# A pairwise bilinear kernel on one core: W loaded packed over 128 partitions and spread by copies inside SBUF

## The chip, the cores and the metric

The kernel runs on one core of one Trainium2 chip. The metric is device time in microseconds for one execution; lower is better. The engines are named as in the profile: PE is TensorE, DVE is VectorE, ACT is ScalarE, POOL is GpSimd, SP is SyncE, which here only issues DMAs. PEld is the weight load of TensorE.

## What is computed

The input `r_x` holds 2048 samples of 26 fields with 32 values each. For each of the 325 pairs (i, j), i < j, the reference computes a bilinear product:

```
I, J = np.triu_indices(26, k=1)          # 325 pairs
v_i = x[:, I, :]
v_j = x[:, J, :]
t = einsum('bpd,ped->bpe', v_i, W) + b   # W: 325 x 32 x 32, b: 325 x 32
return t * v_j                           # 2048 x 325 x 32, fp32
```

The output is 85.2 MB, the input x 6.8 MB, and W has 325 x 32 = 10400 columns of 32 values.

## The kernel before, in words

**Tiles.** The 2048 samples are 16 tiles of 128, one sample per partition. A tile's output is 128 x 10400 values, in one of two buffers (`out_sb[t % 2]`). Four buffers hold x (`x_sb`), two the turned x (`x_stack`).

**Products in four parts.** For exactness each fp32 number is split in a high part in fp32r and a low part that is left over. The 32 values of field i are put four times side by side as high, low, high, low (`x_parts`: ACT writes the high ones in `x_high`, L257, POOL or in tile 0 DVE the low ones in `x_low`, L202 and L340). TensorE turns this 128 x 128 block against an identity (`turn`, L427) into a bank in PSUM, and ACT empties four such blocks at once into `x_stack` (`x_empty`, L265). W stands against it in `W_stack`, four groups of 32 partitions: two with the high part of W, two with the low part. One matmul over 128 rows so sums all four partial products (`products`, L443). The bias is a matmul of its own (`bias`, L435) from `bias_rows`, which is filled by three DMAs from SBUF to SBUF (L165).

**Units.** The 10400 columns are cut into 11 units of at most 1024 columns (two fields i each, the last unit fields 19 to 24), each in one of three PSUM slots. After its products a unit is multiplied by x_j out of PSUM: by DVE (`multiply`, L355), or for units 1, 5 and 8 by POOL (L212) after ACT has copied the slot to SBUF (`copy`, L273). In tile 0 `FIRST_GPS` says that only unit 8 is POOL's.

**W at the start.** W comes from HBM four times over, so that all 128 partitions hold it: 128 x 10400 fp32 into `W_raw`, which is the memory of `out_sb[1]`, in six loads on ACT's queue (L239). Then, in 12 steps, ACT writes the high part for all partitions (`w_high`, L246), and DVE overwrites partitions 64 to 127 by the low part (`w_low`, L345). Steps 0 and 1 are the halves of unit 0, each later step one unit. In tile 0 TensorE waits ahead of a unit's products for its step (L480), and DVE runs the low parts between the multiplies.

**Order.** All orders are written out by hand. SP's queue carries x, b, the bias copies and then for every tile its stores in the order of `STORES` (three per tile; `FIRST` and `LAST` cut tile 0 and tile 15 finer, L70 to L72) and the x load of four tiles on. A store waits on `vec_done` and `gps_done` for its unit; it can hold several fields, and names the unit after which all of them are done. `TURNS` groups the fields for turning, `PIECES` the fields for splitting x, and `FIRST_TURNS` and `USUAL_TURNS` say how many turns TensorE does ahead of each unit's products: with them 25 turns of the next tile are done when a tile begins.

Of the kernel before, what the change touches and what calls it, by code (L numbers as in the profile page):

```python
# [32 lines left out]
def pairwise_bilinear_kernel(nc: bass.Bass, x: bass.AP, W: bass.AP, b: bass.AP, out: bass.AP):  # L33
# [17 lines left out]

    FIRST_GPS = (8,)
# [7 lines left out]
    PIECES = [(5, 13), (0, 5), (13, 19), (19, F - 1)]  # L60
# [16 lines left out]
    FIRST_TURNS = [4, 4, 4, 3, 2, 0, 5, 5, 5, 5, 5]  # L77
# [3 lines left out]
    def stores_of(t):  # L81
        return FIRST if t == 0 else LAST if t == TILES - 1 else STORES
# [16 lines left out]
    with ctx:  # L99
# [83 lines left out]
        def _(pool):  # L183
# [50 lines left out]

        @block.scalar
        def _(act):
            for c, (lo, hi) in enumerate(W_LOADS):
# [42 lines left out]
            x_empty(0, 1)  # L280
# [11 lines left out]
            w_high(6)
            x_high(1, 0)
            w_high(7)
            x_high(1, 1)
            w_high(8)
            x_high(1, 2)
            w_high(9)
# [7 lines left out]
            copy(0, 8)
            x_high(2, 0)
            x_empty(1, 4)
            x_high(2, 1)
            x_empty(1, 5)  # L310
            x_empty(1, 6)
            x_high(2, 2)
            x_high(2, 3)
# [202 lines left out]
```

## Time and profile before

| | |
|---|---|
| time, median of 3 runs | 270.67 us (270.65 to 270.98) |
| the profiled execution, its own time | 270.85 us |
| its span, first to last instruction | 269.1 us |
| busy: PE, PEld | 213.1 us (79%), 170.4 us (63%) |
| busy: DVE, ACT, POOL | 171.6 us (64%), 140.8 us (52%), 181.7 us (68%) |
| DMA | 97.69 MB, mean 363 GB/s over the span |
| of it HBM read, written | 12.18 MB, 85.20 MB |
| shares of the chain that ended last | DMA 36%, PE 36%, DVE 8%, issue 5%, POOL 3% |

Busy time is the time in which an engine ran an instruction. The DMA share is the mean busy share of the core's 16 DMA engines; a share near 1 means that all of them had work throughout. The share can exceed 1 a little in a short window. The granted clock is given as a share of 2.4 GHz; 0.5 is the lower level, 1.2 GHz. The chain is the sequence of waits followed back from the last instruction.

### The profile page before, as it was taken

Reading aid. Unit: us, or ns where it says so; the run is one execution under the profiler, and the core shown is the slowest. Engines: PE = TensorE matmul, PEld = TensorE weight load, DVE = VectorE, ACT = ScalarE, POOL = GpSimd, SP = SyncE. Lnnn points to the kernel's source line nnn. Section 1 sums busy time; section 2 is a strip of 40 time slices with the busy share of each in tenths; the row PEclk is TensorE's granted clock in tenths of the full one; section 3 lists DMA queues with packets and bytes.
Section 4 is the critical chain, followed back from the end, with each engine's and each line's share of the span. In section 5 each row is a group of like instructions: output and inputs, shape, how many; then the busy total and the mean of one; then the engine's idle time right before and its main releaser. Section 6 shows DMA issues by size and latency. Waiting matters only on the chain.

```text
span 269.1 us, 3834 instructions
## 1 busy us (share of the span) xinstructions
PE 213.1 (79%) x1284; PEld 170.4 (63%) x1308; DVE 171.6 (64%) x331; ACT 140.8 (52%) x235; POOL 181.7 (68%) x161
## 2 busy tenths in 40 slices
PE   7219667999999997979797988989797979997000
PEld 2107346788888785868586877878686868875000
DVE  3605999478777685767658584858576667788000
ACT  4506856475666755656473828383746566433000
POOL 5000537498989896979696978797878787768000
PEclk9757998699999999999999999999999999999555
DMA  7992353809999999999999999999999999999991
GB/s 248 424 382 85 117 231 137 295 1 429 362 438 416 428 423 432 418 447 401 447 402 450 394 443 400 448 399 446 395 445 401 430 411 386 418 456 404 413 374 45
DMA packets 12888, 97.69 MB, mean 363 GB/s; under 512 B 1861, under 2 KB 2373, under 8 KB 8773
## 3 DMA queue, kind: packets, MB, share of 16 engines
q1 hardware_dynamic: 12005, 92.13, 82.8%
q10 hardware_dynamic: 864, 5.33, 4.9%
q8 instruction: 10, 0.16, 0.2%
q14 instruction: 9, 0.07, 0.1%
HBM read 12.18 MB, written 85.20 MB: 362 GB/s over the span
## 4 chain that ended last, share of the span: by engine, by line
DMA 36%; PE 36%; DVE 8%; issue 5%; POOL 3%; ACT 2%; SPq 1%; POOLq 1%
DMA x_sb<-in_r_x_dram 31%; PE slot L443 16%; PE slot L435 13%; PE turned L427 7%; DVE out_sb L355 4%; DMA bias_rows<-b_parts 4%; DVE W_stack L345 3%; POOL out_sb L212 3%; DMA b_sb<-in_L_rec_b_dram 2%; ACT x_stack L265 1%; POOLq L99 1%; SPq L165 1%; SPq L174 0%; POOL x_parts L202 0%; ACT t_sb L273 0%
## 5 line engine op out<-in xcount | busy, mean ns | idle before, releaser
L355 DVE TENSOR_TENSOR out_sb<-slot,x_sb 128x544 f32<-128x544 f32 (+19 forms) x308 | 153.3, 555 | 70.4 <-PE slot L443 67.1
L443 PE MATMUL slot<-W_stack,x_stack 128*128 128x512 f32 (+15 forms) x560 | 143.1, 367 | 4.7 <-DVE W_stack L345 4.7
L212 POOL TENSOR_TENSOR out_sb<-t_sb,x_sb 128x768 f32<-128x768 f32 (+2 forms) x92 | 117.0, 1296 | 36.4 <-issue 18.8
L427 PE MATMUL turned<-ident_r,x_parts 128*128 128x128 f32 x400 | 106.7, 330 | 18.5 <-ACT x_stack L265 14.0
L435 PE MATMUL slot<-bias_rows,ones 128*128 128x512 bf16 (+1 forms) x312 | 108.3, 389 | 9.9 <-DMA bias_rows<-b_parts 8.5
L443 PEld LDWEIGHTS slot<-W_stack,x_stack 128*128 128x128 f32 x560 | 99.1, 197 | 17.8 <-issue 3.2
L427 PEld LDWEIGHTS turned<-ident_r,x_parts 128*128 128x128 f32 x400 | 78.6, 201 | 24.1 <-ACT x_stack L265 17.0
L265 ACT ACTIVATE x_stack<-turned 128x512 fp32r<-128x512 f32 (+1 forms) x112 | 59.7, 547 | 47.5 <-PE turned L427 47.2
L202 POOL TENSOR_TENSOR x_parts<-x_sb,x_parts 128x384 fp32r<-128x384 f32 (+2 forms) x60 | 63.7, 1075 | 30.1 <-ACT x_parts L257 30.0
L273 ACT ACTIVATE t_sb<-slot 128x1024 f32<-128x1024 f32 x46 | 47.2, 1026 | 31.2 <-PE slot L443 31.2
L435 PEld LDWEIGHTS slot<-bias_rows,ones 128*128 128x128 bf16 x336 | 31.9, 98 | 31.1 <-issue 9.8
L257 ACT ACTIVATE x_parts<-x_sb 128x512 fp32r<-128x512 f32 (+1 forms) x64 | 34.0, 532 | 23.1 <-DMA x_sb<-in_r_x_dram 23.1
L345 DVE TENSOR_TENSOR W_stack<-out_sb,W_stack 64x1024 fp32r<-64x1024 f32 (+2 forms) x12 | 13.8, 1157 | 1.7 <-ACT W_stack L246 1.4
L246 ACT ACTIVATE W_stack<-out_sb 128x1024 fp32r<-128x1024 f32 (+2 forms) x12 | 10.9, 916 | 0.0
L406 PE MATMUL slot<-warm 128*128 128x512 bf16 x12 | 5.3, 632 | 1.3 <-DVE warm L332 1.3
L406 PEld LDWEIGHTS slot<-warm 128*128 128x128 bf16 x12 | 1.6, 144 | 4.0 <-issue 2.8
L257 ACT ACT_TABLE_LOAD x1 | 1.3, 1283 | 4.0 <-issue 4.0
L340 DVE TENSOR_TENSOR x_parts<-x_sb,x_parts 128x384 fp32r<-128x384 f32 (+2 forms) x4 | 2.3, 574 | 0.9 <-ACT x_parts L257 0.9
L362 DVE CAST b_parts<-b_sb 112x96 bf16<-112x96 f32 x1 | 0.2, 210 | 3.1 <-DMA b_sb<-in_L_rec_b_dram 3.1
L191 POOL TENSOR_SCALAR_AFFINE_SELECT ones<-ones 128x896 bf16<-128x896 bf16 x1 | 1.0, 979 | 0.1
L194 POOL TENSOR_SCALAR_AFFINE_SELECT ones<-ones 128x896 bf16<-128x896 bf16 x1 | 1.0, 979 | 0.1
L332 DVE MEMSET warm<- 128x256 f32 x1 | 0.3, 272 | 0.9 <-PEq L495 0.9
(12 smaller groups left out, 3.6 us busy)
## 6 DMA issues: line engine op xcount, KB each, us to landing
out_dram<-out_sb SPq DMA_DIRECT2D x14, 2816.0 KB, 14.8
out_dram<-out_sb SPq DMA_DIRECT2D x14, 1504.0 KB, 14.9
out_dram<-out_sb SPq DMA_DIRECT2D x14, 880.0 KB, 17.1
x_sb<-in_r_x_dram SPq DMA_DIRECT2D x16, 416.0 KB, 15.6
out_dram<-out_sb SPq DMA_DIRECT2D x2, 784.0 KB, 9.9
out_sb<-in_L_rec_W_dram ACTq DMA_DIRECT2D x1, 1536.0 KB, 13.1
out_dram<-out_sb SPq DMA_DIRECT2D x2, 720.0 KB, 7.2
out_sb<-in_L_rec_W_dram ACTq DMA_DIRECT2D x1, 1360.0 KB, 16.9
```

The source lines that it names most:

```text
L202: nc.gpsimd.tensor_tensor(low, src, high.bitcast(fp32), ALU.subtract).then_inc(low_done, 1)
L212: last = nc.gpsimd.tensor_tensor(out_sb[t % 2][:, a:a + w], t_sb[n % 2][:, at:at + w], x_sb[t % RING][:, i + 1:F, :].rearrange("p f d -> p ...
L246: nc.scalar.activation(W_stack[:, a:z], W_raw[:, a:z], ACT.Copy).then_inc(w_high_done, 1)
L257: nc.scalar.activation(high, src, ACT.Copy).then_inc(high_done, 1)
L265: nc.scalar.activation(x_stack[t % 2][:, at:at + n], turned[(t * NT + c) % T_BANKS][:, 0:n], ACT.Copy).then_inc(x_stacked, 1)
L273: nc.scalar.activation(t_sb[n % 2][:, 0:w], slot[(t * NU + u) % SLOTS][:, 0:w], ACT.Copy).then_inc(copied, 1)
L345: nc.vector.tensor_tensor(W_stack[P // 2:P, a:z], W_raw[P // 2:P, a:z], W_stack[P // 2:P, a:z].bitcast(fp32), ALU.subtract).then_inc(w_low ...
L355: last = nc.vector.tensor_tensor(out_sb[t % 2][:, a:a + w], slot[(t * NU + u) % SLOTS][:, at:at + w], x_sb[t % RING][:, i + 1:F, :].rearra ...
L406: nc.tensor.matmul(slot[0][:, 0:BANK], warm[:, 0:P], warm[:, :], start=True, stop=True)
L427: done = nc.tensor.matmul(turned[j % T_BANKS][:, at:at + P], x_parts[t % 2][:, i, :, :].rearrange("p r d -> p (r d)"), ident_r[:, :], star ...
L435: nc.tensor.matmul(slot[(t * NU + u) % SLOTS][:, lo:hi], ones[:, n // 3, :], bias_rows[:, at:at + hi - lo], start=True, stop=False)
L443: done = nc.tensor.matmul(slot[(t * NU + u) % SLOTS][:, a:z], x_stack[t % 2][:, place[i] * P:(place[i] + 1) * P], W_stack[:, unit_at[u] + ...
```

## The change

The first two units of W (2048 columns, `SPREAD`) are loaded four times over as before. The other 8352 columns are loaded once: cut into four quarters of 2088 columns (`PACKED`), with quarter c on the 32 partitions from 32c. ACT writes the high part of the packed block and DVE its low part, each in two halves, into free columns of `W_raw`. Then 16 DMAs from SBUF to SBUF copy for each quarter the high part to partition groups 0 and 1 of `W_stack` and the low part to groups 2 and 3. TensorE waits in tile 0 for the quarters that a unit needs (`blocks_of`); DVE and POOL wait for all copies ahead of tile 1, as its output overwrites `W_raw`.

With it go changes of order: b and the first load of W are issued by ACT, all other loads by SP; units 1 and 5 of tile 0 are POOL's as well; `PIECES` begins with fields 7 to 11; four turns stand at the start and 16 turns of the next tile are ahead when a tile begins; the order of splitting and emptying x on ACT and POOL moves accordingly, and `x_high` waits for the turns of its own fields only; tile 1 is stored in the nine pieces of `LAST`.

```diff
+SPREAD = 4 * BANK
+PACKED = (COLS - SPREAD) * D // P
...
-    FIRST_GPS = (8,)
+    FIRST_GPS = (1, 5, 8)
...
-    PIECES = [(5, 13), (0, 5), (13, 19), (19, F - 1)]
+    PIECES = [(7, 12), (0, 7), (12, 19), (19, F - 1)]
...
-    W_STEPS = [(0, BANK), (BANK, 2 * BANK)] + [(unit_at[u], unit_at[u] + unit_cols[u]) for u in range(1, NU)]
-    NW = len(W_STEPS)
-    W_LOADS = [(0, 1), (1, 2), (2, 4), (4, 6), (6, 9), (9, NW)]
+    W_STEPS = [(0, BANK), (BANK, 2 * BANK), (2 * BANK, SPREAD)]
+    P_STEPS = [(0, PACKED // 2), (PACKED // 2, PACKED)]
+    NW, NS = len(W_STEPS), len(P_STEPS)
+    F_AT, H_AT, L_AT = SPREAD, SPREAD + PACKED, SPREAD + 2 * PACKED
+    assert L_AT + PACKED <= COLS
+
+    def blocks_of(u):
+
+        return max(0, -(-(unit_at[u] + unit_cols[u] - SPREAD) // PACKED))
...
-    FIRST_TURNS = [4, 4, 4, 3, 2, 0, 5, 5, 5, 5, 5]
+    FIRST_TURNS = [0, 4, 4, 4, 4, 5, 0, 4, 4, 4, 4]
...
-        return FIRST if t == 0 else LAST if t == TILES - 1 else STORES
+        return FIRST if t == 0 else LAST if t in (1, TILES - 1) else STORES
...
+        def load_w(eng, c):
+            a, z = ((0, 2 * BANK), (2 * BANK, SPREAD))[c]
+            eng.dma_start(W_raw[:, a:z], W[:, a:z]).then_inc(w_in[c], 16)
+
+        def load_packed(eng, k):
+            a, z = P_STEPS[k]
+            eng.dma_start(W_raw[:, F_AT + a:F_AT + z], W_packed[:, a:z]).then_inc(packed_in[k], 16)
+
+        def packed_views(k):
+            a, z = P_STEPS[k]
+            return (W_raw[:, F_AT + a:F_AT + z], W_raw[:, H_AT + a:H_AT + z], W_raw[:, L_AT + a:L_AT + z])
...
             load_x(sp, 0)
-            sp.dma_start(b_sb[:, :], b).then_inc(b_in, 16)
+            load_packed(sp, 0)
+            load_w(sp, 1)
+            load_packed(sp, 1)
             load_x(sp, 1)
...
+            sp.wait_ge(packed_high, NS)
+            for c in range(PARTS):
+                a = SPREAD + c * PACKED
+                for q in range(PARTS):
+                    if c == 0 and q == 2:
+                        sp.wait_ge(packed_low, NS)
+                    at = H_AT if q < 2 else L_AT
+                    sp.dma_start(W_stack[q * D:(q + 1) * D, a:a + PACKED].bitcast(fp32),
+                                 W_raw[c * D:(c + 1) * D, at:at + PACKED]).then_inc(w_copied[c], 16)
             load_x(sp, 2)
             load_x(sp, 3)
...
+            def p_high(k):
+                src, high, _ = packed_views(k)
+                act.wait_ge(packed_in[k], 16)
+                nc.scalar.activation(high.bitcast(fp32r), src, ACT.Copy).then_inc(packed_high, 1)
...
-                    act.wait_ge(x_turned, (t - 1) * NT)
+                    act.wait_ge(x_turned, (t - 2) * NT + max(turn_of[i] for i in range(*PIECES[p])) + 1)
...
+            def p_low(k):
+                src, high, low = packed_views(k)
+                dve.wait_ge(packed_high, k + 1)
+                nc.vector.tensor_tensor(low.bitcast(fp32r), src, high, ALU.subtract).then_inc(packed_low, 1)
...
-            for _ in range(8):
+            for _ in TURNS[0]:
...
                     if t == 0:
-                        pe.wait_ge(w_low_done, u + 2)
+                        if u < 2:
+                            pe.wait_ge(w_low_done, u + 2)
+                        for c in range(blocks_of(u - 1) if u else 0, blocks_of(u)):
+                            pe.wait_ge(w_copied[c], PARTS * 16)
```

The order on SP's queue at the start of the program. The names are those of the buffers and, in brackets, of the semaphores waited for. Before:

```order
L150 DMA x_sb0<-in_r_x_dram 128x832
L160 DMA b_sb<-in_L0_rec_b_dram 112x96
L150 DMA x_sb1<-in_r_x_dram 128x832
L165 DMA bias_rows<-b_parts 7x16x96 [waits b_split,bias_zero]
L165 DMA bias_rows<-b_parts 7x16x96 [waits b_split] x2
L150 DMA x_sb2<-in_r_x_dram 128x832
L150 DMA x_sb3<-in_r_x_dram 128x832
L174 DMA out_0_dram<-out_sb0 128x544 [waits vec_done]
```

The same stretch of SP's queue now, up to the first store:

```order
L164 DMA x_sb0<-in_r_x_dram 128x832
L172 DMA out_sb1<-in_W_packed_dram 128x1044
L168 DMA out_sb1<-in_L0_rec_W_dram 128x1024
L172 DMA out_sb1<-in_W_packed_dram 128x1044
L164 DMA x_sb1<-in_r_x_dram 128x832
L193 DMA bias_rows<-b_parts 7x16x96 [waits b_split,bias_zero]
L193 DMA bias_rows<-b_parts 7x16x96 [waits b_split] x2
L201 DMA W_stack<-out_sb1 32x2088 [waits packed_high]
L201 DMA W_stack<-out_sb1 32x2088
L201 DMA W_stack<-out_sb1 32x2088 [waits packed_low]
L201 DMA W_stack<-out_sb1 32x2088 x13
L164 DMA x_sb2<-in_r_x_dram 128x832
```

Three loads of W and the 16 copies now stand ahead of x of tiles 2 and 3 and of all stores; b is gone from this queue.

On DVE, the first units of tile 0 before, with the low parts of W (`W_stack`) and the multiplies (`out_sb0`) taking turns:

```order
L340 TENSOR_TENSOR x_parts0<-x_sb0,x_parts0 128x12x32 [waits high_done]
L355 TENSOR_TENSOR out_sb0<-slot0,x_sb0 128x544 [waits filled]
L355 TENSOR_TENSOR out_sb0<-slot0,x_sb0 128x480
L345 TENSOR_TENSOR W_stack<-out_sb1,W_stack 64x512 [waits w_high_done]
L345 TENSOR_TENSOR W_stack<-out_sb1,W_stack 64x1024 [waits w_high_done]
L355 TENSOR_TENSOR out_sb0<-slot1,x_sb0 128x576 [waits filled]
L355 TENSOR_TENSOR out_sb0<-slot1,x_sb0 128x448
L345 TENSOR_TENSOR W_stack<-out_sb1,W_stack 64x1024 [waits w_high_done]
```

The same place on DVE now:

```order
L378 TENSOR_TENSOR W_stack<-out_sb1,W_stack 64x512 [waits w_high_done] x2
L384 TENSOR_TENSOR out_sb1<-out_sb1 128x1044 [waits packed_high] x2
L373 TENSOR_TENSOR x_parts0<-x_sb0,x_parts0 128x14x32 [waits high_done] x2
L378 TENSOR_TENSOR W_stack<-out_sb1,W_stack 64x1024 [waits w_high_done]
L373 TENSOR_TENSOR x_parts0<-x_sb0,x_parts0 128x12x32 [waits high_done]
L393 TENSOR_TENSOR out_sb0<-slot0,x_sb0 128x544 [waits filled]
L393 TENSOR_TENSOR out_sb0<-slot0,x_sb0 128x480
L393 TENSOR_TENSOR out_sb0<-slot2,x_sb0 128x512 [waits filled]
```

All work on W now stands ahead of the first multiply, the two packed low parts among it (L384), and unit 1 (slot 1) is no longer DVE's in tile 0.

## Rows read from the trace of the kernel before

**Rows 1.** The page, part 2: granted clock, DMA share, rate in 40 slices.

```profile
PEclk9757998699999999999999999999999999999555
DMA  7992353809999999999999999999999999999991
GB/s 248 424 382 85 117 231 137 295 1 429 362 438 416 428 423 432 418 447 401 447 402 450 394 443 400 448 399 446 395 445 401 430 411 386 418 456 404 413 374 45
```

**Rows 2.** Windows: stretch, length, PE, PEld, DVE, ACT, POOL busy (count), PEclk, DMA share, GB/s.

```profile
0.00:60.00 60.00, 39.72 (x187) 28.63 (x190) 37.61 (x58) 31.71 (x52) 23.65 (x26) 0.83 0.56 215
2.00:10.00 8.00, 5.63 (x19) 2.33 (x17) 3.86 (x11) 4.97 (x9) 2.28 (x3) 1.00 0.99 381
10.00:19.00 9.00, 0.45 (x1) 0.29 (x1) 2.20 (x3) 1.19 (x2) 0.00 (x0) 0.53 1.01 407
50.00:52.00 2.00, 2.00 (x9) 1.61 (x8) 0.70 (x2) 0.57 (x2) 0.00 (x0) 0.62 0.98 245
53.00:60.00 7.00, 7.00 (x47) 5.84 (x46) 5.12 (x9) 5.12 (x10) 7.00 (x7) 1.00 0.01 1
60.00:100.00 40.00, 39.67 (x260) 32.98 (x263) 30.58 (x65) 25.55 (x45) 37.71 (x34) 1.00 0.99 410
100.00:240.00 140.00, 126.29 (x802) 103.19 (x815) 95.64 (x193) 81.17 (x137) 112.73 (x98) 1.00 1.01 422
240.00:261.00 21.00, 7.40 (x43) 5.58 (x42) 7.78 (x17) 2.35 (x3) 7.56 (x6) 0.73 1.00 415
```

**Rows 3.** Chain that ended last, start-up: start us, us, what.

```profile
7.70 11.65 DMA bias_rows<-b_parts
...
19.49 0.58 PE slot L435
...
26.41 1.29 DVE out_sb L355 x2
...
27.73 1.22 DVE W_stack L345
...
42.07 3.15 POOL out_sb L212 x2
```

**Rows 4.** Groups by line, 0 to 60 us: busy, mean ns | idle before.

```profile
L345 DVE TENSOR_TENSOR W_stack<-out_sb,W_stack 64x1024 fp32r<-64x1024 f32 (+2 forms) x12 | 13.8, 1157 | 1.7 <-ACT W_stack L246 1.4
...
L246 ACT ACTIVATE W_stack<-out_sb 128x1024 fp32r<-128x1024 f32 (+2 forms) x12 | 10.9, 916 | 0.0
```

**Rows 5.** Timeline of SP's DMA issues: start us, us, what, count.

```profile
8.53 0.92 SPq L150 DMA_DIRECT2D x_sb<-in_r_x_dram  x2
23.45 24.54 SPq L174 DMA_DIRECT2D out_dram<-out_sb  x13
...
59.84 5.04 SPq L174 DMA_DIRECT2D out_dram<-out_sb  x3
...
72.15 5.01 SPq L174 DMA_DIRECT2D out_dram<-out_sb  x3
...
110.63 5.01 SPq L174 DMA_DIRECT2D out_dram<-out_sb  x3
...
124.69 5.39 SPq L174 DMA_DIRECT2D out_dram<-out_sb  x3
```

**Rows 6.** Timeline of the engines in the first 50 us: start us, us, what.

```profile
5.81 1.13 ACT L246 ACTIVATE W_stack<-out_sb 128x512 fp32r<-128x512 f32 x2
...
7.98 0.60 ACT L265 ACTIVATE x_stack<-turned 128x512 fp32r<-128x512 f32 x1 [1.03 <-PE turned L427]
...
9.72 1.05 ACT L246 ACTIVATE W_stack<-out_sb 128x1024 fp32r<-128x1024 f32 x1
...
30.06 5.75 POOL L202 TENSOR_TENSOR x_parts<-x_sb,x_parts 128x512 fp32r<-128x512 f32 x4 [25.65 <-ACT x_parts L257]
...
46.45 1.18 DVE L355 TENSOR_TENSOR out_sb<-slot,x_sb 128x192 f32<-128x192 f32 x6 [0.51 <-PE slot L443]
```

**Rows 7.** Waits in total: engine line, waited for, us, times, longest.

```profile
PE turned L427 <- ACT x_stack L265: 14.0, 10, 1.7
```

More of the change, by code:

```diff
@@ L125, in pairwise_bilinear_kernel @@
         x_in = [sem(f"x_in{n}") for n in range(RING)]
-        w_in = [sem(f"w_in{c}") for c in range(len(W_LOADS))]
+        w_in = [sem(f"w_in{c}") for c in range(2)]
+        packed_in = [sem(f"packed_in{k}") for k in range(NS)]
         b_in = sem("b_in")
@@ L138, in pairwise_bilinear_kernel @@
         w_low_done = sem("w_low_done")
+        packed_high = sem("packed_high")
+        packed_low = sem("packed_low")
+        w_copied = [sem(f"w_copied{c}") for c in range(PARTS)]
         x_turned = sem("x_turned")
@@ L216, in multiply @@
                 last.then_inc(gps_done, 1)
-            for p in range(NP):
-                x_low(1, p)
             pool.wait_ge(x_in[0], 16)
+            x_low(1, 0)
+            multiply(0, 1)
+            x_low(1, 1)
+            x_low(1, 2)
+            x_low(1, 3)
+            multiply(0, 5)
+            x_low(2, 0)
             multiply(0, 8)
-            for p in range(NP):
-                x_low(2, p)
+            for c in range(PARTS):
+                pool.wait_ge(w_copied[c], PARTS * 16)
             pool.wait_ge(w_low_done, NW)
@@ L278, in _ @@
             x_empty(0, 0)
+            p_high(0)
+            p_high(1)
             x_high(0, 1)
[L280 removed]
             x_high(0, 2)
@@ L283, in _ @@
             x_high(0, 3)
+            x_empty(0, 1)
             x_empty(0, 2)
-            w_high(3)
+            x_high(1, 0)
             x_empty(0, 3)
-            w_high(4)
+            copy(0, 1)
+            x_high(1, 1)
             x_empty(0, 4)
-            w_high(5)
+            x_high(1, 2)
             x_empty(0, 5)
             x_empty(0, 6)
[L292 to L298, printed above, removed]
             x_high(1, 3)
             x_empty(1, 0)
-            w_high(10)
+            copy(0, 5)
             x_empty(1, 1)
-            w_high(11)
+            x_high(2, 0)
+            copy(0, 8)
             x_empty(1, 2)
             x_empty(1, 3)
[L306 to L313, printed above, removed]
-            for t in range(1, TILES):
+            for t in range(1, TILES):
+                x_high(t + 1, 1)
+                x_empty(t, 4)
+                copy(t, 1)
+                x_high(t + 1, 2)
+                x_empty(t, 5)
+                x_empty(t, 6)
+                x_high(t + 1, 3)
                 x_empty(t + 1, 0)
-                copy(t, 1)
+                copy(t, 5)
+                x_empty(t + 1, 1)
                 x_high(t + 2, 0)
-                x_empty(t + 1, 1)
-                x_high(t + 2, 1)
+                copy(t, 8)
                 x_empty(t + 1, 2)
-                copy(t, 5)
-                x_high(t + 2, 2)
                 x_empty(t + 1, 3)
-                x_high(t + 2, 3)
-                copy(t, 8)
-                x_empty(t + 1, 4)
-                x_empty(t + 1, 5)
-                x_empty(t + 1, 6)
         @block.vector
@@ L372, in _ @@
             w_low(1)
+            p_low(0)
+            p_low(1)
             x_low(1)
@@ L376, in _ @@
             x_low(3)
-            multiply(0, 0)
-            w_low(3)
-            w_low(4)
-            multiply(0, 1)
-            w_low(5)
-            multiply(0, 2)
-            w_low(6)
-            multiply(0, 3)
-            w_low(7)
-            multiply(0, 4)
-            w_low(8)
-            multiply(0, 5)
-            w_low(9)
-            multiply(0, 6)
-            w_low(10)
-            multiply(0, 7)
-            w_low(11)
-            multiply(0, 9)
-            multiply(0, 10)
+            for u in range(NU):
+                if not by_gps(0, u):
+                    multiply(0, u)
+            for c in range(PARTS):
+                dve.wait_ge(w_copied[c], PARTS * 16)
             for t in range(1, TILES):
@@ L498 @@
     bias = _np.asarray(inputs['L0_rec_b'])
+    turned = w[order].transpose(2, 0, 1).reshape(D, COLS)
+    parts = P // D
     laid = {
         'r_x': _np.ascontiguousarray(inputs['r_x']),
-        'L0_rec_W': _np.tile(w[order].transpose(2, 0, 1).reshape(D, COLS), (P // D, 1)),
+        'L0_rec_W': _np.ascontiguousarray(_np.tile(turned[:, :SPREAD], (parts, 1))),
+        'W_packed': _np.ascontiguousarray(turned[:, SPREAD:].reshape(D, parts, PACKED).transpose(1, 0, 2).reshape(P, PACKED)),
         'L0_rec_b': _np.ascontiguousarray(_np.pad(bias[order].reshape(COLS), (0, GROUPS * GROUP - COLS)).reshape(B_ROWS, B_COLS)),
```

21 lines of the change are left out of this document (9 added, 12 removed).

## The prediction, made before the changed kernel was run

> **What bounds the kernel now.** I read the DMA row of the page first [rows 1]: from slice 10 on the 16 DMA engines are busy at 90% or more in every slice but the last. The windows by stage [rows 2] put numbers on it: from 60 us to 261 us the DMA share is 0.99 to 1.01 at 410 to 422 GB/s, although the TensorE there idles up to a tenth of the time. So the back of the kernel is a queue of stores that never runs dry, and no faster engine can shorten it. Before 60 us it does run dry. The share from 0 to 60 us is 0.56, so 60 x 0.44 = 26 us of DMA time lie idle there. That is what a change at the start can win.
>
> Why it is idle is told by the chain of waits [rows 3]: the copy of the bias rows, issued at 7.70 us, lands 11.65 us later, behind the W load that keeps all DMA engines at share 1.01 from 10 to 19 us [rows 2], and TensorE's first unit starts only at 19.49 us. From 25 us the chain alternates between VectorE's split of W (L345, 1.22 us) and its multiply (L355, 1.29 us), so tile 0 produces a unit in some 2.6 us. The costs of the whole split stand in the groups by line [rows 4]: 13.8 us on VectorE, 10.9 us on ScalarE. Last, the store issues [rows 5]: tile 0 stores from 23.45 us, tile 1 not before 59.84 us, since its first store holds fields 4 to 14 and so needs six units; hence 7 us with share 0.01.
>
> **How I sum.** The saturated part is taken as one price. From the first store of tile 1 (59.84) to the end of the span (269.1) are 209.3 us: 15 tiles of stores, their x loads and the end. One tile more costs 124.69 - 110.63 = 14.1 us, from two first stores in the saturated part [rows 5]. If t is the moment from which the queue no longer runs dry and all 16 tiles are still to be stored, the span is t + 223.4, plus whatever later gap there is. To the span come 1.75 us (the profiled execution took 270.85 us for a span of 269.1; the median is 270.67 us, 0.2 us less).
>
> **What the change removes.** W was 128 x 10400 x 4 bytes, 5.32 MB; now 1.05 MB (units 0 and 1) and 1.07 MB (packed) are loaded, 2.12 MB. With x of tiles 0 and 1 and b, 3.0 MB are queued ahead of the copies; at the 381 GB/s of the window 2 to 10 us [rows 2] they are in by 2 + 7.9 = 9.9 us. VectorE's 13.8 us become two splits of 0.65, one of 1.22 and two packed ones of about 1.25 us each (1044 columns, by the 1024-column split of 1.22 in [rows 3]), 5.0 us in all; ScalarE's 10.9 become about 4.3. That ends the alternation of split and multiply: tile 0 is then paced by a multiply of 1.29 us or by the arrival of W.
>
> **What it adds.** Sixteen copies of 32 partitions by 2088 columns, 4.28 MB, on SP's queue ahead of x of tiles 2 and 3 and of every store. *Start.* In [rows 6] ScalarE splits two half units of W until 6.94 us and empties the first turned bank until 8.58; two packed splits of 1.05 us each then end at 10.7 us. The packed data is in by 2 + 2.55 / 0.381 = 8.7 us, so it does not hold them up. VectorE's two packed splits end by 9.65 + 2 x 1.25 = 12.2 us; only the third copy on waits for them, with two copies ahead of it to move. With something over 1 us from issue to first bytes (an estimate: slice 1 of the DMA row, 6.7 us long and opened by loads, is 7 tenths full, so some 2 us pass at the start, the issue included [rows 1]) the copies move from 12 us. The bias rows precede them in the queue. They land at best right behind x of tile 1, at about 10 us, at worst when they did before, 7.70 + 11.65 = 19.35 us [rows 3]; what they waited for is gone, so I take the near end and keep 7 us for the range. *Duration.* Best: the speed of the W load, 407 GB/s, 10.5 us. Worst: the slowest stretch in which the DMA engines are still full, 50 to 52 us, share 0.98 but 245 GB/s [rows 2], 17.5 us. I take 17.5. Every transfer in the trace that reached 400 GB/s spans 128 partitions with one end in HBM; these span 32 with both ends in SBUF, and the one transfer of that kind, the bias rows, is the slow one of the trace [rows 3]. Issuing sixteen DMAs costs SP about 0.46 us each (0.92 for two x loads [rows 5]), 7.4 us, under the transfer. Behind them x of tiles 2 and 3, 0.85 MB, takes 2.0 us. So t = 12 + 17.5 + 2.0 = 31.5 us.
>
> Here the Trainium skill speaks against the change: SBUF — State Buffer, section "Door 1: The DMA port swizzle (why `[64,N]` ≈ `[32,N]`)", says that 32 neighbouring partitions reach only 8 of the 16 DMA ports, with an asymptote of about 218 GB/s. By that page the copies would take an estimated 19.6 us and the kernel 259.8 us. No row of this trace shows a large transfer on 32 partitions.
>
> **What the stores wait for after t.** TensorE needs the first quarter for units 2 and 3, the second from unit 4, the third from 6, the fourth from 8. By 31.5 us units 0 to 7 (4.2 MB, 10 us of stores) are through, so the queue is fed. Units 8 to 10 follow the last quarter (29.5 us) in three multiplies of 1.29 us with TensorE's own work between, about 5 us: tile 0 ends at 34.5. In before, tile 0's last multiply ended at 46.45 + 1.18 = 47.6 us [rows 6] and tile 2's first store was issued at 72.15 [rows 5], 24.5 us later, with TensorE for part of that time at the lower of its two clocks, 1.2 GHz (granted 0.8 and 0.6 of full speed in the slices from 40 to 54 us [rows 1]). So tile 2's first store comes at 59.0 us. The stores of tiles 0 and 1 and one x load (11.1 MB at 415 GB/s, 26.7 us) end at 58.2. One gap of 0.8 us, say 1.0; 0 to 3 for the range. Tile 1's stores are now nine instead of three, so no gap stands ahead of tile 1. GpSimd's two extra units in tile 0, 3.15 us each by its unit 8 [rows 3], lie in time in which it waited 25.65 us [rows 6]; if that cover went, tile 0 would end 6 us later and the gap grow by as much. x of tile 2 now lands after the copies and ScalarE waits for it ahead of its copy of unit 8; both come within 3 us of each other, inside those 5 us.
>
> Sum: 31.5 + 223.4 + 1.0 = 255.9 us of span, 257.7 us.
>
> **The rivals.** *Copies at load speed* (chance 0.20): 10.5 instead of 17.5 us, 250.7 us. For it: the engines give the same 25 GB/s each in every full window; against it: the 32 partitions. *Copies so slow that nothing is won* (0.08, slower): if each byte costs an engine twice because it is both read from and written to SBUF, the rate is half of 245, the copies take 35 us, t = 49, no gap remains, 274.2 us. It decides from 30.7 us of copying, 139 GB/s, where t reaches 44.7 and the span is the old one. No row excludes it, none shows it. *The queue runs dry in tiles 1 and 2* (0.09): TensorE waits for W in tile 0 and may stay at the lower clock level, as in the slices named, and GpSimd gains work; with a 7 us hole as at 53 to 60 us [rows 2] instead of 1.0 the time is 263.7 us. *The shorter look-ahead* (0.05): 16 instead of 25 of the next tile's transposes are ahead when a tile starts. TensorE is busy 126.29 of 140 us in the saturated part [rows 2], 12.7 us of a 14.1 us tile, so one wait of the 1.4 us that it had for ScalarE (14.0 us in 10 waits [rows 7]) is free, and half as much beyond that, 0.7 us in 13 tiles, gives 266.8 us. *The copies and the gap just eat the gain* (0.03): no change.
>
> **How the numbers follow.** The forecast holds 0.55 with 257.7 us. All but the slow copies and the even case are faster: 0.55 + 0.20 + 0.09 + 0.05 = 0.89; within 0.2%, about what a measurement of this kernel can tell from no change, 0.03; slower 0.08. The range must take in copies at load speed without a gap (249.7) and the bounds of the bias rows, the hole and the look-ahead (up to 267): 249 to 267 us.
>
> **What would show it.** Right: TensorE's first unit at 11 to 13 us; no split of W between the multiplies of tile 0; the sixteen copies at a DMA rate near 245 GB/s from 12 to about 30 us; the first store issued at about 21 us with its bytes moving at 31; a DMA share near 1 from 33 us on but for a hole of a few us at tile 2; store issues 14 us apart afterwards. Wrong: copies that end at 23 us, or after 42 us; a hole of 5 us or more before tile 2's or tile 3's stores; tiles over 14.1 us apart. The unsure step is the rate of the copies, which no row of this kind prices.

## The result, and the profile after

| | before | after |
|---|---|---|
| median of 4 runs each | 270.75 us | 262.72 us (262.48 to 263.74) |
| ratio | | 0.971 [0.968, 0.974] |
| profiled execution | 270.85 us | 262.75 us |
| its span | 269.1 us | 260.7 us |

The kernel is 8.0 us faster. The forecast was 257.7 us, 13.0 us faster, so the sign and the range held, and 5.0 us of the gain did not come. They went in the first 38 us.

The page, part 2, of the kernel after (40 slices of 6.5 us), against [rows 1]:

```profile
PEclk9855699999999999999999999999999999999655
DMA  6699999999999999999999999999999999999960
GB/s 209 264 204 210 209 256 413 419 408 416 447 391 440 412 454 398 442 415 433 409 437 414 433 418 427 421 419 428 430 410 428 422 426 431 424 420 419 414 252 32
```

Counted from 1, as the prediction counts them, the two holes of before (slices 4 to 7, and slice 9 with 0) are gone: from slice 3 on the DMA engines are full. But in slices 3 to 5 they are full at half the rate (204 to 210 GB/s). The windows say it more sharply (stretch, length, PE, PEld, DVE, ACT, POOL busy, PEclk, DMA share, GB/s, as in [rows 2]):

```profile
10.00:12.00 2.00, 0.00 (x0) 0.00 (x0) 1.33 (x2) 2.00 (x4) 0.00 (x0) 0.61 0.50 168
12.00:14.00 2.00, 1.79 (x5) 1.15 (x5) 2.00 (x4) 2.00 (x5) 0.00 (x0) 0.50 0.37 75
14.00:34.00 20.00, 17.24 (x64) 12.66 (x63) 9.42 (x15) 7.62 (x14) 7.15 (x7) 0.58 1.00 208
34.00:38.00 4.00, 3.26 (x27) 2.88 (x25) 1.00 (x2) 1.18 (x3) 1.97 (x3) 1.00 0.88 242
37.00:38.00 1.00, 1.00 (x12) 0.92 (x10) 1.00 (x2) 0.58 (x2) 0.03 (x1) 1.00 0.99 379
38.00:60.00 22.00, 19.73 (x125) 15.77 (x124) 15.52 (x33) 14.50 (x26) 19.60 (x18) 1.00 1.03 413
60.00:240.00 180.00, 166.26 (x1078) 136.46 (x1078) 127.67 (x259) 107.94 (x179) 152.13 (x132) 1.00 1.01 424
```

From 14 to 34 us the share is 1.00 at 208 GB/s: these are the sixteen copies. From 38 us on it is 1.01 or more at 413 to 424 GB/s, so up to 240 us the stores never leave the queue empty again. What stands between is read from SP's issues (start, length, what, count, as in [rows 5]) and from the chain that ended last (start, length, what, as in [rows 3]):

```profile
4.61 2.71 SPq L193 DMA_DIRECT2D bias_rows<-b_parts  x3
12.08 19.11 SPq L201 DMA_DIRECT2D W_stack<-out_sb  x16
31.23 2.42 SPq L164 DMA_DIRECT2D x_sb<-in_r_x_dram  x2
33.70 11.68 SPq L211 DMA_DIRECT2D out_dram<-out_sb  x13
45.43 1.13 SPq L164 DMA_DIRECT2D x_sb<-in_r_x_dram  x1
46.65 10.94 SPq L211 DMA_DIRECT2D out_dram<-out_sb  x9
...
63.53 5.42 SPq L211 DMA_DIRECT2D out_dram<-out_sb  x3
69.40 0.85 SPq L164 DMA_DIRECT2D x_sb<-in_r_x_dram  x1
76.78 5.33 SPq L211 DMA_DIRECT2D out_dram<-out_sb  x3
```

```profile
1.24 7.24 DMA out_sb<-in_L_rec_W_dram
8.50 1.15 ACT W_stack L285 x2
11.13 2.41 DVE out_sb L384 x2
14.11 1.30 SPq L201
...
29.92 1.26 SPq L201
31.23 6.16 DMA x_sb<-in_r_x_dram
```

The chain at the start no longer goes through the bias rows and the splits between VectorE's multiplies [rows 3]. It goes through the first load of W, the packed splits, and then SP itself, which needs 1.3 us for each copy (in before, an x load took it 0.46 us [rows 5]). The engine timeline shows the steps ahead of that (bracket: idle time before, and what ended it):

```profile
8.50 1.15 ACT L285 ACTIVATE W_stack<-out_sb 128x512 fp32r<-128x512 f32 x2 [3.93 <-DMA out_sb<-in_L_rec_W_dram]
10.03 2.02 ACT L290 ACTIVATE out_sb<-out_sb 128x1044 fp32r<-128x1044 f32 x2
11.13 2.40 DVE L384 TENSOR_TENSOR out_sb<-out_sb 128x1044 fp32r<-128x1044 f32 x2 [0.67 <-ACT out_sb L290]
12.21 1.01 PE L461 MATMUL slot<-bias_rows,ones 128*128 128x512 bf16 x2 [4.96 <-DMA bias_rows<-b_parts]
...
24.80 1.30 PE L469 MATMUL slot<-W_stack,x_stack 128*128 128x512 f32 x3 [0.19 <-DMA W_stack<-out_sb]
```

ScalarE stands 3.93 us for the first load of W, whose split begins at 8.50 us; in before it began at 5.81 [rows 6]. The load is now one of 512 KB on ScalarE's queue (7.24 us), where before two of 256 KB came first (4.6 us in the median of the two); whether its size or the loads on SP's queue beside it make it land so late was not taken apart. TensorE begins its first unit at 12.21 us instead of 19.49 [rows 3], when the bias rows have landed: they end its wait of 4.96 us. For a copied quarter the trace books only 0.19 us of waiting, but tile 0 runs in step with the copies. Units 2, 4, 6 and 8, the first that need a new quarter, start their products at 19.32, 24.80, 29.79 and 34.98 us. The last copies of those quarters land at about 19.2, 24.7, 29.6 and 34.8 us (issue plus time to landing: 14.11 + 5.1, 19.39 + 5.3, 24.52 + 5.1, 29.92 + 4.9). TensorE, at a granted clock of 0.58 from 14 to 34 us, is busy for 17.24 of these 20 us, so the trace does not tell which of the two sets the pace. The splits themselves, two lines against the two of [rows 4] (groups by line, 0 to 60 us: busy, mean ns | idle before):

```profile
L378 DVE TENSOR_TENSOR W_stack<-out_sb,W_stack 64x512 fp32r<-64x512 f32 (+1 forms) x3 | 2.5, 866 | 3.4 <-ACT W_stack L285 3.4
L384 DVE TENSOR_TENSOR out_sb<-out_sb 128x1044 fp32r<-128x1044 f32 x2 | 2.4, 1242 | 0.7 <-ACT out_sb L290 0.7
```

Together 4.9 us on VectorE in place of 13.8.

**Where 5.0 us of the gain went.** Sixteen copies of 261 KB are 4.28 MB; at 208 GB/s they last 20.6 us, from 14.0, where the engines become full, to 34.6 (the last lands at 34.8 us). Tile 2 of x lands at 31.23 + 6.16 = 37.4 us, tile 3 at about 38.6 (issued at 32.6, landing 6.0 us later), and the rate is back at 379 GB/s from 37 us on. So t, the moment from which the queue is full with all stores still to come, is 37.4 us instead of 31.5: 2.0 us by the later start, 3.1 by the slower copies, 0.8 by x (2.8 instead of 2.0). These three parts are rough, as 0.15 MB are copied before 14.0 us and the last copies overlap the x loads. The gap of 1.0 us at tile 2 did not come. 31.5 + 5.9 + 223.4 - 0 = 260.8 us; the span is 260.7. (With the landing of tile 3's x as t the sum would be 262.0.) The theory that follows: the end of the kernel is the end of the copies plus a constant, and the copies are slow because each one has only 32 partitions at either end. The rivals: a price per DMA (sixteen small ones, SP 1.3 us each); SBUF at both ends, whatever the partitions; a single queue; and that the gain comes from tile 1's nine pieces rather than from the copies.

### The profile page after: what moved, and what is told of

It is laid out like the page before. It is cut to its first block, busy times and chain, and to the rows that moved or that the text cites. A ratio compares the mean times of both kernels' runs of the same rounds, so it can differ in the third digit from the quotient of the medians.

```text
span 260.7 us, 3894 instructions
## 1 busy us (share of the span) xinstructions
PE 214.3 (82%) x1308; PEld 171.6 (66%) x1308; DVE 160.5 (62%) x320; ACT 138.5 (53%) x230; POOL 184.3 (71%) x165
## 4 chain that ended last, share of the span: by engine, by line
PE 41%; POOL 16%; DMA 13%; issue 7%; ACT 7%; SPq 7%; DVE 1%; POOLq 1%; ACTq 0%; DVEq 0%
PE slot L469 19%; PE slot L461 15%; POOL out_sb L249 10%; DMA out_dram<-out_sb 8%; PE turned L453 7%; SPq L201 7%; POOL x_parts L239 6%; ACT t_sb L317 6%; DMA out_sb<-in_L_rec_W_dram 3%; DMA x_sb<-in_r_x_dram 2%; DVE out_sb L384 1%; POOLq L109 1%; ACT W_stack L285 0%; ACT x_stack L309 0%; ACT out_sb L290 0%
## 5 line engine op out<-in xcount | busy, mean ns | idle before, releaser
L393 DVE TENSOR_TENSOR out_sb<-slot,x_sb 128x544 f32<-128x544 f32 (+18 forms) x304 | 151.3, 553 | 71.6 <-PE slot L469 64.4
L249 POOL TENSOR_TENSOR out_sb<-t_sb,x_sb 128x576 f32<-128x576 f32 (+2 forms) x96 | 121.4, 1287 | 35.9 <-ACT t_sb L317 34.6
L461 PE MATMUL slot<-bias_rows,ones 128*128 128x512 bf16 x336 | 115.4, 393 | 11.0 <-DMA bias_rows<-b_parts 5.0
L453 PE MATMUL turned<-ident_r,x_parts 128*128 128x128 f32 x400 | 109.0, 342 | 9.7 <-POOL x_parts L239 4.7
L239 POOL TENSOR_TENSOR x_parts<-x_sb,x_parts 128x448 fp32r<-128x448 f32 (+2 forms) x60 | 61.9, 1043 | 18.4 <-ACT x_parts L301 18.4
L301 ACT ACTIVATE x_parts<-x_sb 128x320 fp32r<-128x320 f32 (+1 forms) x64 | 34.0, 533 | 3.7 <-DMA x_sb<-in_r_x_dram 3.6
L378 DVE TENSOR_TENSOR W_stack<-out_sb,W_stack 64x512 fp32r<-64x512 f32 (+1 forms) x3 | 2.5, 866 | 3.4 <-ACT W_stack L285 3.4
L285 ACT ACTIVATE W_stack<-out_sb 128x512 fp32r<-128x512 f32 (+1 forms) x3 | 2.2, 761 | 3.9 <-DMA out_sb<-in_L_rec_W_dram 3.9
L384 DVE TENSOR_TENSOR out_sb<-out_sb 128x1044 fp32r<-128x1044 f32 x2 | 2.4, 1242 | 0.7 <-ACT out_sb L290 0.7
L373 DVE TENSOR_TENSOR x_parts<-x_sb,x_parts 128x448 fp32r<-128x448 f32 (+2 forms) x4 | 2.2, 570 | 0.0
```

Source lines behind the costliest of these rows:

```text
L239: nc.gpsimd.tensor_tensor(low, src, high.bitcast(fp32), ALU.subtract).then_inc(low_done, 1)
L249: last = nc.gpsimd.tensor_tensor(out_sb[t % 2][:, a:a + w], t_sb[n % 2][:, at:at + w], x_sb[t % RING][:, i + 1:F, :].rearrange("p f d -> p ...
L301: nc.scalar.activation(high, src, ACT.Copy).then_inc(high_done, 1)
L384: nc.vector.tensor_tensor(low.bitcast(fp32r), src, high, ALU.subtract).then_inc(packed_low, 1)
L393: last = nc.vector.tensor_tensor(out_sb[t % 2][:, a:a + w], slot[(t * NU + u) % SLOTS][:, at:at + w], x_sb[t % RING][:, i + 1:F, :].rearra ...
L453: done = nc.tensor.matmul(turned[j % T_BANKS][:, at:at + P], x_parts[t % 2][:, i, :, :].rearrange("p r d -> p (r d)"), ident_r[:, :], star ...
```

## The experiments

Each diff is against the kernel after, unless it says otherwise, and is shortened: `...` marks what is left out, such as the counts in the waits for the copies. Ratios are to the kernel before, timed on the same chip. Differences in us from the kernel after compare different chips, on which the median of the kernel before lay between 270.74 and 271.55 us; one under about 1 us says little. In the expectations a "path" is a supposed way into SBUF that several partitions share.

**1. The same bytes over 128 partitions.** Sixteen copies as before, each 522 columns over all partitions.

```
-   at = H_AT if q < 2 else L_AT
-   sp.dma_start(W_stack[q * D:(q + 1) * D, a:a + PACKED] ..., W_raw[c * D:(c + 1) * D, at:at + PACKED]) ...
+   at = (H_AT if q < 2 else L_AT) + q * PACKED // PARTS
+   to = a + q * PACKED // PARTS
+   sp.dma_start(W_stack[:, to:to + PACKED // PARTS] ..., W_raw[:, at:at + PACKED // PARTS]) ...
```

> The sixteen copies move the same 4.28 MB with 128 partitions by 522 columns each instead of 32 by 2088, so the parts of W land in the wrong places (the products are of the wrong W; all other work is the same). In the changed kernel the copies ran from 14 to 35 us at 205 GB/s. Theory 32 (the few partitions of each copy set the rate): about 400 GB/s, 10.5 us, the stores start 10.5 us earlier, at about 27 us, and the time falls to 252 to 254 us. Rival SBUF (a byte read from and written to SBUF by the same DMA engine costs twice): 205 GB/s, 262.7 us. Rival per DMA (1.3 us for each DMA whatever it moves): 16 x 1.3 = 21 us, 262.7 us.

Measured: 253.95 us, ratio 0.936 [0.933, 0.940]. SP's issues and the window of the copies:

```profile
12.69 10.42 SPq L202 DMA_DIRECT2D W_stack<-out_sb  x16
```

```profile
14.00:24.00 10.00, 7.98 (x38) 6.36 (x39) 6.61 (x11) 5.49 (x10) 2.74 (x3) 0.72 1.02 388
```

With the number of DMAs, the bytes and the memories unchanged, the rate is 388 GB/s instead of 208. That refutes a limit of some 208 GB/s for SBUF to SBUF, and a price of 1.3 us per DMA. It also tells what SP's 1.3 us were: here an issue takes 10.42 / 16 = 0.65 us, about the time that one copy of 0.267 MB lasts at 388 GB/s (0.69); in the kernel after, 0.267 MB at 208 GB/s last 1.28. SP issues at the pace of the transfers; it does not set it. At that rate the copies last 11.0 us instead of 20.6, 9.6 less, and the kernel is 8.8 us faster (9.4 by the two ratios): nearly all that the copies lose is lost to the end. Tile 0's results come sooner with them; tile 2's first store is issued at 56.28 us instead of 63.53. TensorE's granted clock is back at 1.00 from 20 us here, in the kernel after only from 31; how much of the sooner results is due to that was not separated.

**2. Half as many copies, of 64 neighbouring partitions** (0 to 63, then 64 to 127).

```
-   for q in range(PARTS):
+   for h in range(2):
...
+       at = H_AT if h == 0 else L_AT
+       sp.dma_start(W_stack[h * 64:h * 64 + 64, a:a + PACKED] ..., W_raw[h * 64:h * 64 + 64, at:at + PACKED]) ...
...
```

> Eight copies of 64 partitions by 2088 columns, partitions 0 to 63 onto themselves and 64 to 127 onto themselves, 4.28 MB in all (again the wrong W in the products). Theory 32 in the form that the rate goes with the number of partitions: about 400 GB/s, 10.5 us, 252 to 254 us. Theory 32 in the form that neighbouring partitions 0 to 63 reach no more paths than 0 to 31: 205 GB/s, 21 us, 262.7 us. Rival SBUF: 205 GB/s, 262.7 us. Rival per DMA: 8 x 1.3 = 10.4 us, 252 to 254 us.

Measured: 260.73 us, ratio 0.961 [0.958, 0.965]; while they run:

```profile
22.00:34.00 12.00, 8.13 (x38) 5.77 (x39) 4.05 (x7) 4.66 (x9) 7.63 (x7) 0.86 1.01 226
```

Twice the partitions and half the DMAs give 226 GB/s against 208. So neither the number of partitions alone nor the number of DMAs sets the rate.

**3. 64 partitions from the middle**, 32 to 95 (groups 1 and 2), in four copies, one for each quarter; then groups 0 and 3 in eight copies of 32. All of them wait for both packed splits.

```
+   sp.wait_ge(packed_low, NS)
    for c in range(PARTS):
        a = SPREAD + c * PACKED
...
+       sp.dma_start(W_stack[32:96, a:a + PACKED] ..., W_raw[32:96, H_AT:H_AT + PACKED]) ...
+   for c in range(PARTS):
+       a = SPREAD + c * PACKED
+       for q in (0, 3):
+           sp.dma_start(W_stack[q * D:(q + 1) * D, a:a + PACKED] ..., W_raw[q * D:(q + 1) * D, L_AT:L_AT + PACKED]) ...
...
```

> First four copies of partitions 32 to 95 (64 by 2088 each, 2.14 MB), then eight of 32 partitions (0 to 31 and 96 to 127, 2.14 MB); the wrong W in the products again, and the first copy waits for both packed splits. Theory 32 in the form of paths (32 to 63 on one half of them, 64 to 95 on the other): the first four at about 400 GB/s, 5.3 us, the last eight at 205 GB/s, 10.4 us, 15.7 us in all, 257 to 258 us. In the form of a count of partitions: the same only if 64 partitions ran fast in the run with 0 to 63 as well. Rival SBUF: 205 GB/s throughout, 262.7 us. Rival per DMA: 12 x 1.3 = 15.6 us, but evenly over the time, so the first four at 400 GB/s as well; the run with eight copies tells this apart.

Measured: 261.99 us, ratio 0.966 [0.962, 0.970]. The four copies, the eight, and the windows after them:

```profile
16.00:20.00 4.00, 2.55 (x11) 2.02 (x9) 1.51 (x3) 1.55 (x3) 0.31 (x1) 0.69 1.06 388
20.00:30.00 10.00, 5.14 (x17) 3.97 (x18) 1.98 (x3) 2.18 (x4) 2.25 (x3) 0.60 0.95 241
30.00:38.00 8.00, 6.98 (x40) 5.63 (x39) 3.86 (x6) 4.43 (x10) 5.74 (x6) 0.87 1.00 378
38.00:40.00 2.00, 2.00 (x18) 1.85 (x17) 1.09 (x2) 1.91 (x4) 2.00 (x3) 1.00 0.21 78
...
60.00:65.00 5.00, 4.60 (x30) 3.76 (x30) 3.23 (x6) 3.04 (x5) 5.00 (x5) 1.00 0.60 242
```

The four run at 388 GB/s, as fast as 128 partitions, and the eight fall back to about 240. In these runs it is not how many partitions but whether they reach across the middle: 0 to 63 gives 226, 32 to 95 gives 388. The time, though, missed what was expected: the rate is back at 378 GB/s from 30 us on, in the kernel after at 379 only from 37 us on, and yet the kernel is only 0.7 us faster (1.4 by the two ratios). TensorE waits 5.9 us for W at 18.5 us, because the first quarter is complete only when its copies to groups 0 and 3, now behind all four wide ones, have landed; tile 0's results are then late, and the queue runs dry at 38 us (2 us at share 0.21) and at 60 us (5 us at 0.60), 3.6 us in all. The rate was right, the order of arrival was not.

**4. Two queues.** Copies to the two lower quarters of partitions on SP's queue, to the two upper on GpSimd's; then the same with GpSimd's in the order 2, 3, 0, 1 of the sources, so that both queues seldom read the same partitions.

```
-       for q in range(PARTS):    # SP's copies
...
+       for q in (0, 1):
...
+   pool.wait_ge(packed_low, NS)
+   for c in range(PARTS):        # second kernel: for c in (2, 3, 0, 1)
+       a = SPREAD + c * PACKED
+       for q in (2, 3):
+           pool.dma_start(W_stack[q * D:(q + 1) * D, a:a + PACKED] ..., W_raw[c * D:(c + 1) * D, L_AT:L_AT + PACKED]) ...
...
```

> The changed kernel with the same sixteen copies in two queues: SP issues the eight to partition groups 0 and 1, GpSimd the eight to groups 2 and 3, both in the order of the quarters, so that copies to the two halves of the partitions (0 to 63, 64 to 127) are in flight at once. Theory of paths, write side alone: up to 400 GB/s, the copies take some 11 us instead of 21, 253 to 255 us. Theory of paths, read side too (both queues read the same quarter, hence the same half): 205 GB/s, 262 us. Rival (each DMA engine moves one packet at a time, and the engines stay in step): 205 GB/s, 262 us.

> The same with GpSimd's queue in the order of quarters 2, 3, 0, 1, so that the queues read from different halves as well. Theory of paths, both sides: 300 to 400 GB/s, copies in 11 to 14 us, 253 to 257 us (the first quarter is complete later, so tile 0 starts unit 2 later). Rival (engines in step): 205 GB/s, 262 us.

Measured: 263.19 us, ratio 0.970 [0.967, 0.973], and 266.08 us, ratio 0.980 [0.977, 0.983]. One window each:

```profile
16.00:30.00 14.00, 11.13 (x42) 8.34 (x40) 4.98 (x8) 5.76 (x11) 7.71 (x11) 0.56 1.01 209
```

```profile
20.00:28.00 8.00, 0.00 (x0) 0.00 (x0) 0.00 (x0) 0.00 (x0) 0.01 (x1) 0.50 1.00 258
```

A second queue adds nothing: 209 GB/s. With sources and destinations kept apart the rate rises to 258, not to 388, and it costs the order: TensorE waits 11.07 us for the first quarter, until 29.08 us, and the kernel is slower than with one queue. Why the crossed order stops at 258 was not separated.

**5. Tile 1's pieces.** The kernel after with three stores in tile 1 instead of nine, and the kernel before with nine.

```
-        return FIRST if t == 0 else LAST if t in (1, TILES - 1) else STORES
+        return FIRST if t == 0 else LAST if t == TILES - 1 else STORES     # and the other way in the kernel before
```

> The changed kernel with tile 1 stored in three pieces, as before the change. My theory: the queue is full of tile 0's stores until about 51 us (37.5 + 5.75 MB at 0.42), and GpSimd's unit 5 of tile 1 ends at 50.2 us, so the large first store comes just in time: 262.7 us, at most 1 us more. Rival (the finer stores of tile 1 are a good part of the gain): a hole of 3 to 7 us ahead of tile 1's first store and 265 to 269 us.

> The kernel before with one part of the change alone: tile 1 stored in nine pieces. The hole of 7 us ahead of tile 1's first store (53 to 60 us) closes, as unit 2 of tile 1 is done at 53 us. My theory: the hole only moves, since the computing sets when tile 2's first store can go (72.15 us), while the stores of tile 1 would end at about 67 us; the span is then 72.15 + 209.3 - 14.1 = 267.3 us, 269 us, 1 to 2 us gained. Rival (the order of the stores is the gain): 265 us or less.

Measured: 262.07 us (261.92 to 262.20), ratio 0.966 [0.963, 0.969]; and 269.64 us, ratio 0.995 [0.993, 0.997].

```profile
50.00:60.00 10.00, 9.41 (x62) 7.59 (x61) 7.75 (x17) 6.54 (x12) 8.29 (x9) 1.00 1.02 429
```

```profile
53.00:60.00 7.00, 7.00 (x48) 5.88 (x46) 5.17 (x9) 5.21 (x10) 6.92 (x6) 1.00 0.62 255
...
70.00:75.00 5.00, 5.00 (x37) 4.31 (x36) 4.00 (x12) 2.67 (x5) 5.00 (x4) 1.00 0.58 237
```

The first line is the kernel after with three pieces: share 1.02 just where the hole might have come. Tile 0's thirteen stores begin later there than in before (33.86 us) and tile 1 is ready sooner (its first store is issued at 50.27 us), so the pieces have nothing to cover. The other two are the kernel before with nine: its hole of 7 us [rows 2] shrinks to 0.38 x 7 = 2.7 us, and a new one of 0.42 x 5 = 2.1 us opens ahead of tile 2, whose first store comes at 72.45 us as it did at 72.15 [rows 5]. Half a per cent remains. So the gain of the change does not come from the pieces. What is left is the packed loading with its copies and the changes of order that go with it (units 1 and 5 to GpSimd, the turns, the pieces of x, the queues); these were not timed apart.

**6. The start of the copies.** The packed loads first in the queue and the packed splits first on ScalarE and VectorE.

```
-            load_x(sp, 0)
             load_packed(sp, 0)
+            load_packed(sp, 1)
             load_w(sp, 1)
-            load_packed(sp, 1)
...
+            load_x(act, 0)             # on ScalarE's queue, ahead of b and W
...
```

> The changed kernel with the packed loads first in SP's queue, x of tile 0 and the first two units of W on ACT's, and the packed splits first on ACT and DVE. In the changed kernel ACT waits 3.9 us for the first load of W and the copies move from 14 us. My theory: the packed data is split by 9 us and the copies move as soon as the loads are out of the queue, at 10 to 11 us; the end moves by the same 3 us, 259 to 260 us. Rival (something else holds the stores after the copies, such as TensorE at its lower clock): 262 us.

Measured: 261.46 us, ratio 0.966 [0.963, 0.968].

```profile
10.77 19.10 SPq L200 DMA_DIRECT2D W_stack<-out_sb  x16
```

```profile
7.71 0.21 DVE L400 CAST b_parts<-b_sb 112x96 bf16<-112x96 f32 x1 [5.32 <-DMA b_sb<-in_L_rec_b_dram]
8.02 2.71 SPq L192 DMA_DIRECT2D bias_rows<-b_parts  x3
```

The copies are issued 1.3 us earlier and the kernel is 1.3 us faster: a smaller step than was expected, but at the same exchange, as far as a difference of this size can tell. ScalarE's packed splits end at 8.56 us (6.48 + 2.08). What held the copies was the bias: b lands later in this order (VectorE waits 5.32 us for it), and the three bias copies stand ahead in SP's queue until 10.73 us.

**7. Fewer bytes to copy.** In the order of experiment 6, 4096 columns of W (four units' worth), then 6144 (six), are loaded to all four groups of partitions from HBM, so that 3.23 MB (then 2.18) are left to copy.

```
-SPREAD = 4 * BANK
+SPREAD = 8 * BANK      # then 12 * BANK; the units loaded wide are split as units 0 and 1 are
...
```

> As the early order, with four units of W loaded four times over at full rate instead of two, so that the copies move 3.23 MB. My theory (the price of the change is the copies' low rate): loads of 3.75 MB until 11.5 us, copies 15.8 us until about 27, stores from 29.5 us, and with a hole of 1 us at tile 2 255 to 256 us. Rival (the splits of W that return to DVE and ACT delay tile 0 by as much): 259 us or more.

> The same with six units loaded four times over; the copies move 2.18 MB. My theory: loads until 13.5 us, copies 10.6 us until 24, stores from 26 us; the computing of tiles 0 to 2 then decides and leaves holes of 3 to 5 us: 253 to 256 us. Rival (splits delay tile 0): 258 us or more.

Measured: 258.34 us, ratio 0.953 [0.952, 0.955], and 263.01 us, ratio 0.971 [0.970, 0.973]. With four units:

```profile
12.00:30.00 18.00, 12.08 (x45) 9.28 (x45) 10.19 (x13) 8.19 (x13) 4.86 (x5) 0.59 1.01 216
...
36.00:40.00 4.00, 4.00 (x32) 3.53 (x31) 2.68 (x9) 2.83 (x6) 4.00 (x4) 1.00 0.65 253
...
60.00:65.00 5.00, 5.00 (x39) 4.43 (x38) 3.93 (x7) 3.37 (x6) 4.57 (x4) 1.00 0.75 314
```

and TensorE's first unit:

```profile
15.47 1.01 PE L468 MATMUL slot<-bias_rows,ones 128*128 128x512 bf16 x2 [6.27 <-DMA bias_rows<-b_parts]
```

With six, the chain that ended last:

```profile
8.26 8.49 DMA bias_rows<-b_parts
16.89 1.01 PE slot L470 x2
...
21.99 1.22 DVE W_stack L384
23.24 1.30 DVE out_sb L399 x2
```

Two units more gain 3.1 us over experiment 6. At 210 GB/s, 1.05 MB less to copy is 5.0 us; two holes, 4 x 0.35 + 5 x 0.25 = 2.6 us, take about half of that back. The second hole stands where tile 2's first store is awaited: 62.31 us, against 62.42 in experiment 6, so its results come no sooner although the stores ahead of it do. A likely reason stands in the trace: the first unit waits for the bias rows until 15.47 us, in experiment 6 only until 12.14. Two more again bring the old start back: the bias rows land 8.49 us after their issue, TensorE starts at 16.89 us, and VectorE alternates between split and multiply, as in [rows 3].

**8. The holes closed.** Tile 2 too in nine pieces, with four units' worth loaded wide, and with three (3072 columns).

```
+        return FIRST if t == 0 else LAST if t in (1, 2, TILES - 1) else STORES
```

> The kernel with four units of W loaded four times over, with tile 2 stored in nine pieces as well. In the run with four units the queue ran dry for some 1.6 us between 60 and 70 us, ahead of tile 2's first store (62.31 us). My theory: that hole closes, as unit 2 of tile 2 is done some 4 us earlier, 256 to 257 us. Rival (the hole moves to tile 3, as it did in the kernel before): 258 us.

> The same with three units loaded four times over. The copies move 3.76 MB at 205 GB/s, 18.3 us instead of 15.8, so the stores start 1.5 us later (the loads are 0.4 MB less), and tile 0 has one split of W less between its units. My theory: 1 to 2 us slower than with four units, 257 to 259 us. Rival (tile 0 is set by the splits on DVE and ACT, not by the copies): as fast or faster.

Measured: 257.62 us, ratio 0.952 [0.946, 0.958], and 258.55 us, ratio 0.955 [0.950, 0.960]. With four units, ahead of tile 2 and of tile 3:

```profile
60.00:70.00 10.00, 9.68 (x68) 8.01 (x66) 7.77 (x18) 6.31 (x12) 8.29 (x9) 1.00 1.03 419
70.00:80.00 10.00, 9.60 (x66) 8.05 (x64) 7.25 (x16) 6.21 (x10) 8.95 (x8) 1.00 0.94 385
```

The hole at 60 us is gone (share 1.03) and a small one (0.06 of 10 us) stands ahead of tile 3, so both theories hold in part. The median is 0.7 us below that of experiment 7, on another chip and with ratios whose intervals overlap, so that gain is not shown. With three units' worth the kernel is 0.9 us slower, about as expected. Experiment 1 aside, the one with four is the fastest kernel of the study: 13.1 us below its own runs of the kernel before, 5.1 us below the kernel after.

## Why the prediction was right in sign and 5.0 us short

- **What bounds the kernel, and the price t + 223.4.** Held within about 1 us: with t read as 37.4 us the sum is 260.8 us, the span 260.7, but another reading of t moves it by 1.2 us. Experiment 1 moved the end with the copies too.
- **TensorE's first unit at 11 to 13 us, no more split of W between the multiplies.** Held: 12.21 us, and VectorE's splits are 4.9 us (forecast 5.0). What set the 12.21 us were the bias rows, taken to land at about 10 us.
- **Start of the copies at 12 us.** Missed by 2.0 us. The step took the first two splits from the timeline of before, where they end at 6.94 us [rows 6]. In the kernel after they begin at 8.50 us, when one load of twice the size lands. The packed splits then end at 12.05 us on ScalarE instead of 10.7 and at 13.53 us on VectorE instead of 12.2. First bytes move at 13 us (150 GB/s from 13 to 14 us), the full share is reached at 14.
- **Duration of the copies, 17.5 us at 245 GB/s.** This is the term that was mis-sized most: 20.6 us at 208 GB/s. 245 GB/s was the slowest full stretch in the trace, and it was taken as a lower bound on the rate; but that stretch moves stores and x loads, none of them with 32 partitions at both ends. The Trainium skill, SBUF — State Buffer, "Door 1: The DMA port swizzle (why `[64,N]` ≈ `[32,N]`)", states 218 GB/s as an asymptote for 32 partitions, because they reach half of the ports. The runs lie within 5% of that figure: 208 for 32 partitions, 226 for 64 neighbours; 64 across the middle and 128 gave 388. The prediction's estimate by that page, 19.6 us, lies 1.0 us from what the copies took, and it was set aside for the 17.5.
- **SP's issues, 7.4 us under the transfer, first store at about 21 us.** Missed: 19.11 us, first store at 33.70 us. The issues are paced by the transfers (experiment 1). It cost little, since the queue they wait for is nearly full (share 0.88 from 34 to 38 us).
- **x of tiles 2 and 3, 2.0 us.** 2.8 us, from the end of the copies at 34.6 us to the landing of tile 2's x.
- **The gap of 1.0 us at tile 2.** Did not come: share 1.03 from 38 to 60 us. Since the stores start 6 us later than forecast, the queue is longer when tile 2 comes. That the missing gap took 1.0 us off the error was luck. In experiments 3 and 7, where the copies are faster or fewer, that hole does come (share 0.60 and 0.75 from 60 to 65 us). So the step was of the right kind; slow copies hid it.
- **The rivals.** Copies at load speed: not this kernel, but experiment 1 shows what it would be, 253.95 us, against 250.7 forecast. Its argument that the engines give 25 GB/s each in every full window was at odds with the row of 245 GB/s at share 0.98 [rows 2], which is 15 each. Slow copies deciding from 139 GB/s: not reached. A dry queue: only in experiments 3, 4 and 7. The shorter look-ahead: it cost nothing that shows; first stores of tiles 2 and 3 stand 76.78 - 63.53 = 13.25 us apart, and the DMA share stays 1.01.
- **Readings that were off without bearing on the result.** TensorE idles more than a tenth of the time from 240 to 261 us (busy 7.40 of 21 us [rows 2]). Units 0 to 7 are 3.9 MB and not 4.2, as unit 2 is field 9 alone, 512 columns. The 44.7 us at which slow copies decide count the gap of 1.0 us in.

TensorE was granted 0.58 of full speed from 14 to 34 us, 0.50 of it, its lower level of 1.2 GHz, from 16 to 30. It had stood idle from 7.25 to 12.21 us before. In the kernel after tile 0 keeps step with the copies even so, and from 38 us on the DMA share is 1.01 or more, so that shows no cost. Whether it is part of the late results in experiments 3, 4 and 7 was not tried.

## What to carry to other kernels

A DMA share of 1.00 says that the engines are occupied, not that they move bytes at their rate (208 and 413 GB/s in one kernel): read the share and the GB/s together, and price a transfer by a row with the same partitions at both ends, or else leave the range open below the slowest row. Partitions 32 to 95 are a better 64 than 0 to 63 (388 and 226 GB/s). Time taken off a transfer that ends a start-up was cashed nearly whole where the computed results came sooner with it (experiment 1: 8.8 of 9.6 us); where they didn't, the queue ran dry later and took about half of it back (experiment 7: 3.1 of 5.0 us).

## What the runs showed that was not expected

- 64 partitions at 388 GB/s and 64 at 226, by which ones they are (experiments 2 and 3). The prediction had no such row; one of the theories of paths foresaw it once the kernel after had been seen.
- Two queues together give 209 GB/s where one gives 208; keeping their sources apart gives 258 (experiment 4).
- An issue on SP took 1.28 us behind slow copies and 0.65 us behind fast ones, for DMAs of equal size.
